# Attention values of two head groups in one PSUM bank, a four-batch ring for the input, and unread matmuls between the stages

### What does this kernel compute?

```python
# x: 16 batches x 512 tokens x 128, all float32; 16 heads of 8
h = layernorm(x) * (1 + ca) + sa                  # ca, sa, ga, cb, sb, gb: per batch, from c
q, k = rms_norm(h @ Wq.T) * qn_w, rms_norm(h @ Wk.T) * kn_w
v = h @ Wv.T
attn = softmax(q @ k.T * 8 ** -0.5)               # per batch and head, 512 x 512
x = x + ga * ((attn @ v) @ Wo.T)
h = layernorm(x) * (1 + cb) + sb
shared = (silu(h @ sg) * (h @ su)) @ sd           # 128 -> 256 -> 128
e, s = argmax(h @ gate_w), sigmoid(max(h @ gate_w))   # one of 32 experts per token
routed = (silu(s*h @ rg[e]) * (s*h @ ru[e])) @ rd[e]  # 128 -> 256 -> 128
x = x + gb * (shared + routed)
```

### What was edited?

`vx` gets 32 columns per head. An even head group has its values in columns 0 to 7 and its ones in column 16, an odd one its values in columns 8 to 15 and its ones in column 17; all else is zero. Groups 0 and 1 accumulate in one bank and groups 2 and 3 in the other, so that two copies, two sets of four transposes and two normalisations remain per batch, each of twice the heads. `z`, the input in SBUF, holds four batches instead of sixteen and is refilled in the loop. Matmuls whose result nobody reads (`keep_clock`) are put at three places of the transition.

```diff
+OG = G // 2
+ZB = 4
-        z = sb("z", [128, NB * T, D])
+        z = sb("z", [128, ZB * T, D])
-        vx = [sb(f"vx{p}", [128, T, H, 16]) for p in range(2)]
+        vx = [sb(f"vx{p}", [128, T, H, 32]) for p in range(2)]
-        EVACUATE_SLOTS = (11, 17, 28, 34)
-        OUT_SLOTS = (14, 20, 30, 36)
+        EVACUATE_SLOTS = (17, 34)
+        OUT_SLOTS = (20, 36)
...
+        def vx_heads(p, t, odd):
+            return vx[p][:, t].rearrange("p t (a b j) c -> p t a b j c", a=OG, b=2)[:, :, :, odd]
...
-            sp.dma_start(z[:, 2 * T:, :], x[2:].rearrange("b (t p) d -> p (b t) d", p=128)).then_inc(x_rest, 16)
+            sp.dma_start(z[:, 2 * T:, :], x[2:ZB].rearrange("b (t p) d -> p (b t) d", p=128)).then_inc(x_third, 16)
...
+            def load_x(b):
+                sp.wait_ge(c_z, b.at(2, 2 - 2 * ZB))
+                sp.dma_start(z[:, z_of(b), :], x[b.add].rearrange("(t p) d -> p t d", p=128)).then_inc(x_more, 16)
...
                 load_mod_c(b)
+                if not first and b.add + ZB - 1 < NB:
+                    load_x(b.plus(ZB - 1))
...
             def evacuate(b, g):
-                act.wait_ge(pv_done, b.at(QUADS, (g + 1) * T))
-                need(act, o_ps, b.at(G, g - 1))
-                nc.scalar.copy(oT[g % 2][:, :], pv[g % 2][:, :]).then_inc(pv_evac, 1)
+                act.wait_ge(pv_done, b.at(QUADS, (g + 1) * 2 * T))
+                need(act, o_ps, b.at(OG, g - 1))
+                nc.scalar.copy(oT[g][:, :], pv[g][:, :]).then_inc(pv_evac, 1)
...
-                v.memset(vx[p][:, :, :, DH:], 0.0).then_inc(dve_const, 1)
+                v.memset(vx[p][:, :, :, :], 0.0).then_inc(dve_const, 1)
...
-                v.tensor_copy(vx[p][:, t, :, 0:DH], ps[:, 2 * D:3 * D].rearrange("p (h d) -> p h d", h=H)).then_inc(a_qkv, 1)
+                values_in = ps[:, 2 * D:3 * D].rearrange("p (a b j d) -> p a b j d", a=OG, b=2, j=HG)
+                for odd in range(2):
+                    last = v.tensor_copy(vx_heads(p, slice(t, t + 1), odd)[:, 0, :, :, odd * DH:(odd + 1) * DH],
+                                         values_in[:, :, odd])
+                last.then_inc(a_qkv, 1)
...
             def normalise(b, g):
-                v.reciprocal(rec[:, g % 2], o[:, :, :, DH]).then_inc(o_rec, 1)
+                v.reciprocal(rec[:, g], o[:, :, :, 2 * DH:2 * DH + 2]).then_inc(o_rec, 1)
...
+                for odd in range(2):
+                    h = (2 * g + odd) * HG
+                    last = v.tensor_tensor(
+                        o_tok[:, :, :].rearrange("p t (h d) -> p t h d", d=DH)[:, :, h:h + HG, :],
+                        o[:, :, :, odd * DH:(odd + 1) * DH],
+                        rec[:, g, :, :, odd:odd + 1].to_broadcast([128, T, HG, DH]), ALU.mult)
+                last.then_inc(o_norm, 1)
...
             def values(b, p, u):
-                if t == 0:
-                    need(pe, o_norm, b.at(G, g - 1))
+                if u % (2 * T) == 0:
+                    need(pe, o_norm, b.at(OG, g // 2 - 1))
                 for j in range(HG):
-                    last = te.matmul(pv[g % 2][32 * j:32 * j + 16, :], vx[p][:, t, g * HG + j, :],
+                    last = te.matmul(pv[g // 2][32 * j:32 * j + 32, :], vx[p][:, t, g * HG + j, :],
                                      probs[(2 * u + j // 2) % NP][:, j % 2 * N:(j % 2 + 1) * N],
-                                     start=(t == 0), stop=(t == T - 1))
+                                     start=(u % (2 * T) == 0), stop=(u % (2 * T) == 2 * T - 1))
...
+            def keep_clock(n):
+                for _ in range(n):
+                    te.matmul(ps_a[:, 0:3 * D], ident[:, :], wT[:, 0:3, :].rearrange("p w d -> p (w d)"), start=True, stop=True)
...
             c_transpose_o(b)
             c_project(b)
+            keep_clock(7)
             c_transpose_h(b)
...
             te.matmul(pv[0][0:1, 128:129], e_tiles[:, :], ones_f[0:E, :], start=True, stop=True).then_inc(t_ps, 1)
+            keep_clock(2)
             pe.wait_ge(t_step, 13)
...
             pe.wait_ge(z_last, T)
+            keep_clock(6)
```

More of the change, by code:

```diff
@@ L164, in layer @@
         stack = sb("stack", [128, 2, T, H, 32], F16)
-        vx = [sb(f"vx{p}", [128, T, H, 16]) for p in range(2)]
+        vx = [sb(f"vx{p}", [128, T, H, 32]) for p in range(2)]
         oT = [sb(f"oT{i}", [128, N]) for i in range(2)]
-        rec = sb("rec", [128, 2, T, HG])
+        rec = sb("rec", [128, 2, T, HG, 2])
         o_tok = sb("o_tok", [128, T, D])
@@ L232, in layer @@
         m_y_bank = [ps_a, ps_c]
-        w_in, c_in, x_first, x_second, x_rest, w_rest, exp_w_in, down_w_in = map(
-            sem, ("w_in", "c_in", "x_first", "x_second", "x_rest", "w_rest", "exp_w_in", "down_w_in"))
+        w_in, c_in, x_first, x_second, x_third, x_more, w_rest, exp_w_in, down_w_in = map(
+            sem, ("w_in", "c_in", "x_first", "x_second", "x_third", "x_more", "w_rest", "exp_w_in", "down_w_in"))
         pool_const, dve_const, pool_start = map(sem, ("pool_const", "dve_const", "pool_start"))
@@ L299, in tiles_of, with z_of, z_tile @@
             return bass.ds(b.at(T, 0), T)
+        def z_of(b):
+            return slice(b.add % ZB * T, (b.add % ZB + 1) * T)
+        def z_tile(b, t):
+            return b.add % ZB * T + t
         def row_of(b):
@@ L602, in attend @@
                             c_copy_hT(prev)
-                        if s == EVACUATE_SLOTS[G - 1] - PAIRS:
-                            evacuate(prev, G - 1)
+                        if s == EVACUATE_SLOTS[OG - 1] - PAIRS:
+                            evacuate(prev, OG - 1)
                         if s in FFN_SLOTS:
@@ L611, in _ @@
             b = Step(NB - 1)
-            evacuate(b, G - 1)
+            evacuate(b, OG - 1)
             c_copy_hT(b)
@@ L672, in _ @@
             for p in range(2):
-                v.memset(vx[p][:, :, :, DH:DH + 1], 1.0).then_inc(dve_const, 1)
+                for odd in range(2):
+                    v.memset(vx_heads(p, slice(None), odd)[:, :, :, :, 2 * DH + odd:2 * DH + odd + 1], 1.0)\
+                        .then_inc(dve_const, 1)
             dve.wait_ge(pool_const, CONSTANTS)
@@ L678, in a_statistics @@
             def a_statistics(b):
+                need(dve, x_more, b.at(16, 16 - 16 * ZB))
                 for t in range(T):
-                    v.bn_stats(stats_a[:, t, :], z[:, tile_of(b, t), :]).then_inc(a_stats, 1)
+                    v.bn_stats(stats_a[:, t, :], z[:, z_tile(b, t), :]).then_inc(a_stats, 1)
                 dve.wait_ge(a_stats, b.at(A_STATS, T))
@@ L684, in a_statistics @@
                     v.bn_aggr(mv_a[:, t, :], stats_a[:, t, :]).then_inc(a_stats, 1)
-            def tile_of(b, t):
-                return b.add * T + t if b.reg is None else bass.ds(b.at(T, t), 1)
             def a_center(b):
@@ L697, in a_center @@
                 for t in range(T):
-                    last = v.scalar_tensor_tensor(h_a[:, t, :], z[:, tile_of(b, t), :], mv_a[:, t, 0:1], mod_a[:, 1, :],
+                    last = v.scalar_tensor_tensor(h_a[:, t, :], z[:, z_tile(b, t), :], mv_a[:, t, 0:1], mod_a[:, 1, :],
                                                   ALU.subtract, ALU.mult)
@@ L795, in normalise @@
             def normalise(b, g):
-                dve.wait_ge(o_ps, b.at(G, g + 1))
-                o = pv[g % 2][:, :].rearrange("p (t j c) -> p t j c", t=T, j=HG)
-                v.reciprocal(rec[:, g % 2], o[:, :, :, DH]).then_inc(o_rec, 1)
[L799 to L802, removed]
+                dve.wait_ge(o_ps, b.at(OG, g + 1))
+                o = pv[g][:, :].rearrange("p (t j c) -> p t j c", t=T, j=HG)
+                v.reciprocal(rec[:, g], o[:, :, :, 2 * DH:2 * DH + 2]).then_inc(o_rec, 1)
+                dve.wait_ge(o_rec, b.at(OG, g + 1))
+                for odd in range(2):
+                    h = (2 * g + odd) * HG
[4 more added lines that the diff above has]
+                last.then_inc(o_norm, 1)
             def c_copy_oT(b):
@@ L816, in c_residual @@
                 dve.wait_ge(c_gated, b.at(2, 1))
-                v.tensor_tensor(z[:, tiles_of(b), :], z[:, tiles_of(b), :], tmp_c[:, :, :], ALU.add).then_inc(c_x1, 1)
+                v.tensor_tensor(z[:, z_of(b), :], z[:, z_of(b), :], tmp_c[:, :, :], ALU.add).then_inc(c_x1, 1)
                 dve.wait_ge(c_x1, b.at(1, 1))
@@ L820, in c_residual @@
                 for t in range(T):
-                    v.bn_stats(stats_c[:, t, :], z[:, tile_of(b, t), :]).then_inc(c_stats, 1)
+                    v.bn_stats(stats_c[:, t, :], z[:, z_tile(b, t), :]).then_inc(c_stats, 1)
                 dve.wait_ge(c_stats, b.at(C_STATS, T))
@@ L831, in c_center @@
                 for t in range(T):
-                    last = v.scalar_tensor_tensor(h_c[:, t, :], z[:, tile_of(b, t), :], mv_c[:, t, 0:1], mod_c[:, 2, :],
+                    last = v.scalar_tensor_tensor(h_c[:, t, :], z[:, z_tile(b, t), :], mv_c[:, t, 0:1], mod_c[:, 2, :],
```

(37 more changed lines are left out.)

### What does the profiler show before the change?

How to read it: one execution, slowest core, us unless ns; L and a number is a source line. 1 busy time by engine, 2 the same in 40 slices (tenths; PEclk the granted TensorE clock), 3 DMA queues, 4 the chain that set the end, 5 groups by cost and what they waited for, 6 DMA issues and landing times.

```text
span 908.2 us, 18704 instructions
## 1 busy us (share of the span) xinstructions
PE 841.7 (93%) x5753; PEld 387.0 (43%) x5754; DVE 630.8 (69%) x2207; ACT 682.6 (75%) x1124; POOL 223.3 (25%) x297
## 2 busy tenths in 40 slices
PE   4599999999999999999999999999999857999994
PEld 2223434343434443434443434434343344666662
DVE  7555959686867777686859595968673464666763
ACT  1398988888898988897979798888889603666652
POOL 2000121212213030303121212121211222565653
PEclk8599999999999999999999999999999967999998
DMA  3996010101001010101010101010100244555551
GB/s 101 327 303 196 2 53 2 54 11 45 30 25 48 9 54 1 54 1 54 1 54 1 54 1 54 1 54 1 48 20 31 92 149 132 155 156 150 158 143 39
DMA packets 42113, 65.05 MB, mean 72 GB/s; under 512 B 5038, under 2 KB 31815, under 8 KB 42000
## 3 DMA queue, kind: packets, MB, share of 16 engines
q1 hardware_dynamic: 35168, 46.32, 18.1%
q0 software_dynamic: 6656, 16.93, 5.2%
q10 hardware_dynamic: 176, 0.40, 0.1%
HBM read 40.11 MB, written 24.56 MB: 71 GB/s over the span
## 4 chain that ended last, share of the span: by engine, by line
PE 76%; DVE 14%; issue 4%; ACT 2%; DMA 1%; SPq 1%; POOL 0%; DVEq 0%; POOLq 0%; ACTq 0%
PE pv L1266 21%; PE sc L1255 13%; PE sc L1443 7%; PE ps_a L1200 5%; DVE stack L764 4%; PE ps_c L1339 3%; PE pv L1274 3%; PE ps_a L1216 3%; PE ps_a L1330 2%; PE ps_a L1331 2%; PE ps_c L1459 2%; PE ps_c L1300 2%; PE ps_a L1459 2%; PE pv L1450 2%; DVE ffn_t L890 2%
## 5 line engine op out<-in xcount | busy, mean ns | idle before, releaser
L546 ACT ACTIVATE arena<-sc 128x1024 f32<-128x1024 f32 x512 | 511.4, 1036 | 95.9 <-PE sc L1255 95.9
L1266 PE MATMUL pv<-arena,vx 128*16 128x512 f32 x2048 | 270.8, 601 | 0.3 <-ACT arena L546 0.2
L1255 PE MATMUL sc<-arena 32*128 32x512 f16 x1024 | 182.5, 387 | 5.4 <-ACT arena L546 3.6
L1255 PEld LDWEIGHTS sc<-arena 32*128 32x128 f16 x1024 | 45.4, 91 | 219.4 <-issue 127.1
L517 POOL DMA_INDIRECT out<-o_tok,m_id x80 | 78.7, 984 | 69.5 <-issue 40.1
L1443 PE MATMUL sc<-wgu,qk_sq 128*128 x160 | 84.2, 609 | 0.3 <-DVE qk L1120 0.3
L489 POOL DMA_INDIRECT expert_rows<-rows,place_i x64 | 64.0, 1000 | 76.5 <-DVE rows L902 51.3
L628 ACT ACTIVATE qk<-sc 128x256 f32<-128x256 f32 x80 | 30.7, 384 | 50.4 <-PE sc L1443 50.4
L1114 DVE SCALAR_TENSOR_TENSOR qk<-qk,sc 128x256 f32<-128x256 f32 x80 | 33.7, 421 | 49.5 <-ACT qk L628 49.4
L718 DVE TENSOR_TENSOR qk<-ps_a,wn_all 128x256 f32<-128x256 f32 x61 | 25.8, 422 | 60.1 <-ACT qk_sq L551 60.1
L473 POOL TENSOR_SCALAR score<-score 128x4 f32<-128x4 f32 x16 | 5.2, 324 | 221.1 <-ACT score L575 221.1
(11 more groups left out here) (239 smaller groups left out, 1374.7 us busy)
## 6 DMA issues: line engine op xcount, KB each, us to landing
stack<-expert_rows SPq DMA_DIRECT2D x51, 194.0 KB
expert_rows<-tmp_c SPq DMA_DIRECT2D x2, 3104.0 KB, 24.8
mod_c<-mod_rows SPq DMA_DIRECT2D x16, 256.0 KB
wgu<-in_L_ffn_routed_gate_w SPq DMA_DIRECT2D x1, 4096.0 KB, 24.2
wgu<-in_L_ffn_routed_up_w SPq DMA_DIRECT2D x1, 4096.0 KB, 35.4
hT<-expert_rows SPq DMA_DIRECT2D x10, 194.0 KB
h_a<-expert_rows SPq DMA_DIRECT2D x10, 194.0 KB
vx<-expert_rows SPq DMA_DIRECT2D x10, 194.0 KB
```

Of the source, the lines that this page charges most:

```text
L546: nc.scalar.activation(probs[s % NP], sc[s % 2][:, :], ACT.Exp, scale=c_reg).then_inc(exp_done, 1)
L1255: last = te.matmul(sc[s % 2][:, n * N:(n + 1) * N], qks[p][q, 1, g, t * 128:(t + 1) * 128], qks[p][q, 0, g, :], start=True, stop=True)
L1266: last = te.matmul(pv[g % 2][32 * j:32 * j + 16, :], vx[p][:, t, g * HG + j, :], probs[(2 * u + j // 2) % NP][:, j % 2 * N:(j % 2 + 1) * N ...
```

### How fast was the old version?

| | before |
|---|---|
| time, median of 3 runs | 908.1 us (907.49 to 908.64) |
| profiled execution, its own time / span | 910.04 us / 908.2 us |
| TensorE busy | 841.7 us (93%) |
| ScalarE busy | 682.6 us (75%) |
| VectorE busy | 630.8 us (69%) |
| exp, 128x1024 (L546) | 512 of 1036 ns |
| value matmuls, 128x512, four side by side (L1266) | 2048 of 601 ns, together 270.8 us |
| transposes of the attention output (L1274) | 256, together 39.6 us |
| projection, 128x384 (L1200) | 122, together 56.9 us |

### What happened to the run time?

The kernel now needs 0.72% less time.

The changed kernel takes 900.94 us (median; 899.25 to 901.53) against 907.8 us (906.29 to 908.64) for the kernel before, a ratio of 0.9928 with a 95% interval of 0.9909 to 0.9946: faster by 6.9 us, where 21 us were forecast. The interval is clear of one, but at 0.7% the change stays within the 2% up to which two kernels are called the same, the outcome that the prediction gave a chance of 0.02. The profiled execution took 901.14 us, with a span of 899.0 us. Timed a second time, next to the kernel before, the changed kernel took 900.23 us against 908.27 us, 0.9902 (0.9867 to 0.9938).

What follows compares the result with a forecast made beforehand. The prediction took the batch loop to be bound by TensorE, with ScalarE close behind, in alternating stretches. From 908.1 us it took 19.5 (loop) and 3 (clock) and added 1.5 (start, last normalise): 887.1 us, range 882 to 893.

Steps and rivals of the forecast that it cites:

- The step that failed: Batch loop: whichever engine sets the pace loses about 0.6 us per removed evacuation and four transposes, 19.5 us in all.
- The wider stationary operand: Value matmuls in the batch loop: 32 columns were expected to cost what 16 do.
- VectorE's doubled copies and products: Batch loop: two vx copies for one and two multiplies per normalise fall on VectorE, which has 10 us slack per batch.
- The ring's loads of the input: Batch loop: the ring of four batches loads x three batches ahead and should be hidden.
- The clock in the transition: Between loop and expert tiles: full clock throughout could return about 6 us; half was counted, 3 us.
- The first expert tiles, the other half of the reason given: Expert tiles at 756 us: they ran at clock 0.50, part of the grounds for about 6 us from full clock.
- The start and the last normalise: Start and last normalise: the larger memset of vx and the longer last normalise take back 1 to 2 us.
- The route to a slower kernel: Batch loop: near 920 us if value matmuls ran 5% longer and VectorE delayed bank and projections; chance of slower 0.03.

### Why was the prediction right in direction and wrong in size?

**The main cause: most of the removed work had run in waits.** The prediction said that whichever engine sets the pace in a stretch loses about 0.6 us for each removed pair of one evacuation and four transposes, so that 32 pairs, two in each batch, give 19.5 us. The steady batch became 0.44 us shorter (43.23 to 42.79 us), not 1.2, and the stretch of 15 batches gave 7.4 us. The two pairs of a batch were worth quite different amounts. With the evacuation at slot 11 and the transposes at slot 14 put back as unread work, a batch of the changed kernel took 0.11 us more. With those of slots 28 and 30 put back it took 0.40 us more, and the time went from 900.94 to 907.23 us, that of the kernel before (906.76 us, timed together with it). In slots 12 to 14 exp follows exp every 0.9 us and sets the pace, and TensorE's four transposes (0.66 us) stood in a gap which the changed kernel's timeline shows as a wait of 0.50 us for exp. At slot 30 TensorE set the pace, but only down to the 0.92 us at which exps follow each other: of some 0.6 us removed, 0.40 counted. The two evacuations stood where ScalarE waited for scores. Slot 28 lasts 2.75 us with its evacuation and without it, and ScalarE's wait there grew from 1.25 to 1.73 us; the evacuation put back into slot 11 made that slot 0.07 us longer.

**The step that failed.** The prediction had seen that stretches bound by TensorE alternate with stretches bound by ScalarE, and then priced each removed pair as if one of its parts always stood on the side that sets the pace: 0.6 us per pair. The runs showed 0.11 and 0.40 us. That term, 19.5 us forecast and 7.4 us measured, is 12 of the 14 us by which the forecast of 887 us was missed. Of the four parts only one, the transposes of slot 30, stood where its own engine set the pace; the other transposes stood in a stretch bound by ScalarE, and both evacuations where ScalarE was waiting. The busy share misled: TensorE's 42.54 of 43 us looked like a saturated engine, yet the exps of slots 12 to 14 start 0.92, 0.90 and 0.90 us apart with 0.66 us of transposes among them and without. By the Trainium skill, "Perfetto Trace Analysis", section "Identifying the Most-Contended Engine", the share of time in which matmuls are shown busy is no good measure of how close TensorE is to its limit, and the busy share of the weight loads is one of two measures to use in its place. The trace agrees: weight loads filled only 17.88 of those 43 us.

**The wider stationary operand** was priced at nothing. With 32 columns alone in the kernel before, a batch took 0.10 us more (597 to 605 ns per value matmul, 94 to 108 ns per weight load), 1.6 us in all. Together the measured parts are -0.11 - 0.40 + 0.10 = -0.41 us per batch, against the measured -0.44: a small miss, and not where the gain went. VectorE's doubled copies and products were put off the path, rightly: no slot in the loop grew by more than 0.05 us, with VectorE busy 32.91 instead of 32.38 us in 43. The ring's loads of the input stayed hidden, as forecast: they land 3.4 us after their issue, and the changed kernel's profile shows no wait for one between 85 and 700 us.

**The clock in the transition** was priced at 3 us, half of what full clock throughout would return. Without the unread matmuls the changed kernel took 903.22 us, 2.3 us more than with them, though not timed together (0.9961 of the kernel before, against 0.9928). The size fits, but only as one of several outcomes: the stretch from the last exp to the matmul that sums the counts takes 24.92 us without them and 21.93 to 23.38 us in the four profiles with them, where the clock still fell to half for a part of that time. The first expert tiles, the other half of the reason given, show no gain: they ran at full clock in both profiles of the changed kernel, and from the count matmul to the end these take 165.4 and 162.4 us, against 163.8 us without the unread matmuls.

**The start and the last normalise** were priced at 1 to 2 us together. The last normalise costs 0.30 us: the transposes that read its result start 1.63 us after those ahead of it, where it was 1.33. The wider memsets of `vx` are on the path: 1.77 us each instead of 0.49, and the first exp comes 2.5 us later. How much of it reaches the second batch depended on when full clock returned: 0.2 us in one run of the changed kernel, 3.0 us in the other. In all five profiles with the wider memsets the second batch begins at 75.5 to 78.4 us, 76.9 on the mean, against 75.3 and 75.6 us in the two with the old start, so about 1.4 us. That fits the price but does not settle it: the kernel before with VectorE held up at the start by six more memsets, 3.9 us in all, took 3.2 to 6.7 us more over its ten runs, while its second batch began only 1.7 us later in the profiled one. What the start costs in the median stays open.

**The route to a slower kernel**, wider value matmuls and late projections at over a microsecond per batch, did not occur: the wider operand cost a tenth of that.

Put together for the profiled runs: +2.5 us at the start, -2.3 us in the first batch, -7.4 us in the loop, -2.2 us to the first expert matmul, +0.3 us in the tiles, in all -9.2 us of span before rounding; the medians differ by 6.9 and 8.0 us. Had the loop step been priced slot by slot, at 0.4 us for slot 30 and near nothing for slot 14, the sum would have been near 900 us.

### What carries over to other kernels?

Where two engines take turns in setting the pace, price each removed instruction at the place where it stands: look at the distance between neighbouring instructions of the other engine there, and count only what lies above that engine's own floor (0.9 us per exp here). Work that stands in a wait is free, and taking it away only turns it into a longer wait. The slot with the longest distance may be a better target (2.75 us at slot 28 of this loop, where the down projections stand); no run here tried it. A cheap test before such a rewrite is to add the same work once more, unread, where it is meant to go or to vanish, and to read the time of a batch.

### What did the hardware show that was not expected?

- Exps of 1.03 us each start 0.90 to 0.92 us apart when they follow each other: four take 3.78 us. The floor of a slot is this distance and not the duration of one.
- An evacuation of 0.60 us before such a row delays the row by less than its length: the next exp starts 0.47 us after it (220.28 to 220.75 us).
- Full clock came back at different times in two runs of the same kernel whose first exps start alike (36.03 and 35.97 us): it was back between 40 and 45 us, and between 45 and 50 us after the start. That moved the second batch by 2.9 us; yet the two runs took 901.14 and 900.98 us, since the stretches behind the last exp differed by 3.0 us the other way, 2.5 us of it in the expert tiles.
- Unread matmuls in a wait of TensorE, which had been 6.1 us long, shortened the stretch around it by 1.5 to 3.0 us. They did not keep the clock at full throughout: it read 0.76 over 720 to 724 us in the changed kernel, and 0.50 over 732 to 736 us in another run with the same unread matmuls. Those before the expert tiles brought nothing that the runs could show.
